# Moving the third spread of row shifts, a key load and the lead work across a stage boundary

**Profiler page.** One profiled execution on the slowest core, in us unless ns is written; L12 is line 12 of the kernel. 1 busy time (PEld: TensorE's weight loads), 2 busy tenths in 40 slices (PEclk: granted clock), 3 DMA queues, 4 the chain that ended last, 5 costly groups with the idle time before them and its releaser, 6 DMA issues. The chain is left out here.

```text
span 2323.3 us, 49625 instructions
## 1 busy us (share of the span) xinstructions
PE 2235.4 (96%) x18768; PEld 1629.6 (70%) x18768; DVE 1817.7 (78%) x2806; ACT 1543.6 (66%) x2751; POOL 1189.8 (51%) x1070
## 2 busy tenths in 40 slices
PE   8999999996999999999999999999999999988995
PEld 6888878873666666666666666666666676776774
DVE  4454434564999999999999999999999999756776
ACT  4333223424888888888888888888888888853231
POOL 1000001113777777777777777777777777841000
PEclk9999999997999999999999999999999999999997
DMA  7554336452222222221223222222122222255330
GB/s 258 156 184 153 121 104 187 151 112 90 45 45 59 62 58 46 53 67 49 55 45 75 45 59 45 74 47 59 45 72 49 59 45 44 54 158 158 92 97 29
DMA packets 330748, 197.87 MB, mean 85 GB/s; under 512 B 180580, under 2 KB 293380, under 8 KB 330532
## 3 DMA queue, kind: packets, MB, share of 16 engines
q1 hardware_dynamic: 320004, 157.59, 26.0%
q0 software_dynamic: 10528, 37.37, 5.7%
HBM read 128.68 MB, written 66.22 MB: 84 GB/s over the span
## 5 line engine op out<-in xcount | busy, mean ns | idle before, releaser
L951 POOL TENSOR_TENSOR probs_t<-probs,probs_t 128x512 f16<-128x512 f32 (+1 forms) x960 | 1105.5, 1159 | 423.2 <-ACT probs_t L1077 404.6
L1068 ACT ACTIVATE probs<-scores_below,score_scales 128x512 f32<-128x512 f32 (+1 forms) x960 | 686.3, 715 | 215.3 <-DVE scores_below L1135 208.3
L1022 PE MATMUL scores_t<-queries_pair,keys_pair 128*128 128x512 f16 (+1 forms) x2880 | 783.7, 382 | 27.7 <-PEq L264 14.1
L1040 PE MATMUL out_acc<-values_hi,probs_t 128*128 128x129 f16 (+1 forms) x7680 | 808.1, 220 | 1.2 <-POOL probs_t L951 1.2
L1040 PEld LDWEIGHTS out_acc<-values_hi,probs_t 128*128 128x128 f16 (+1 forms) x7680 | 623.9, 97 | 112.6 <-POOL probs_t L951 1.5
L1040 PE MATMUL out_acc<-values_lo,probs_t 128*128 128x128 f16 (+1 forms) x3840 | 701.5, 218 | 0.0
L1135 DVE TENSOR_TENSOR scores_below<-scores_t,row_shifts_all 128x512 f32<-128x512 f32 (+1 forms) x960 | 644.4, 675 | 57.5 <-PE scores_t L1022 57.3
L1077 ACT ACTIVATE probs_t<-probs 128x512 f16<-128x512 f32 (+1 forms) x960 | 588.9, 614 | 0.0
L190 DVE TENSOR_REDUCE piece_mins<-lead_scores 128x1 f32<-128x1024 f32 x488 | 543.7, 1114 | 32.6 <-PE lead_scores L182 28.0
L1040 PEld LDWEIGHTS out_acc<-values_lo,probs_t 128*128 128x128 f16 (+1 forms) x3840 | 377.4, 98 | 111.7 <-issue 0.4
L1022 PEld LDWEIGHTS scores_t<-queries_pair,keys_pair 128*128 128x128 f16 (+1 forms) x2880 | 258.0, 99 | 265.9 <-DVE scores_below L1135 47.4
(11 more groups left out here) (181 smaller groups left out, 1978.8 us busy)
## 6 DMA issues: line engine op xcount, KB each, us to landing
queries_scratch<-q_rows SPq DMA_DIRECT2D x32, 512.0 KB, 3.0
queries_pair<-queries_scratch SPq DMA_DIRECT2D x128, 128.0 KB, 4.4
row_shifts_all<-row_shift_scratch SPq DMA_DIRECT2D x64, 256.0 KB, 4.5
heads_scratch<-out_rows_turned SPq DMA_DIRECT2D x256, 64.0 KB, 3.8
raw_area<-heads_scratch SPq DMA_DIRECT2D x64, 256.0 KB, 2.7
fresh_area<-keys_scratch SPq DMA_DIRECT2D x16, 929.0 KB, 7.1
values_scratch<-kv_slots SPq DMA_DIRECT2D x56, 256.0 KB
fresh_area<-values_scratch SPq DMA_DIRECT2D x16, 896.0 KB
```

What stands on the lines that cost most here:

```text
L951: nc.gpsimd.tensor_tensor(pt[0:n, g % 2, c, LO, :], pe_[0:n, m % ERING, :], pt[0:n, g % 2, c, HI, :], ALU.subtract).then_inc(lo_done, 1)
L1022: last = nc.tensor.matmul(sc[0:n, m % SRING, :], ks[:, j % 2, a, c * P:c * P + n], sh.queries_of(g)[:, b, :], start=k == 0, stop=k == 2)
L1040: last = nc.tensor.matmul(oacc[:, n % 2, 0:cols], pt[0:r, g % 2, c, p, u * P:(u + 1) * P], rhs[0:r, j % 2, c, 0:cols], start=c == 0 and te ...
L1068: nc.scalar.activation(pe_[0:n, m % ERING, :], dt[0:n, m % DRING, :], ACT.Exp, scale=sh.score_scale[0:n, B + b:B + b + 1]).then_inc(e_done, 1)
```

**Starting point.**

| what | value |
|---|---|
| measured time, median of 3 | 2320.02 us (2319.81 to 2324.64) |
| the profiled execution's own time | 2325.28 us |
| its span | 2323.3 us |
| PE (TensorE) busy | 2235.4 us, 96% |
| DVE (VectorE) busy | 1817.7 us, 78% |
| ACT (ScalarE) busy | 1543.6 us, 66% |
| POOL (GpSimd) busy | 1189.8 us, 51% |

**Task.**

```python
# B = 4, 256 tokens, width 512; 32 query heads, 4 key/value heads, head size 128
h = layernorm(x)                                  # (4, 256, 512)
hidden = concat([ctx (4, 1601, 512), h], axis=1)  # 1857 keys
q = (h @ Wq).reshape(b, 256, 4, 8, 128)
k = (hidden @ Wk).reshape(b, 1857, 4, 128)
v = (hidden @ Wv).reshape(b, 1857, 4, 128)
attn = softmax(einsum('bqhgd,bkhd->bhgqk', q, k) / sqrt(128))
x = x + einsum('bhgqk,bkhd->bqhgd', attn, v).reshape(b, 256, 4096) @ Wo
x = x + quantized_swiglu_ffn(layernorm(x))
```

**Change tried.**

- The 12 lead units move from the last 12 query heads (20 to 31) to heads 19 to 30.
- Two spreads stay among the query heads; the third becomes the first thing that SyncE does in the attention.
- The keys of the second key/value head are loaded after the query stores of heads 18 and 19, and no longer at the attention's start. Their part of the area is free once the first head's keys are converted, which SyncE waits for.
- The queries of group 3 are loaded together with those of groups 0 to 2, and no longer at the attention's start. The first loads wait for the stores of four pairs of heads in place of three.
- In project, the loop of TensorE over pairs of heads has 9 rounds in place of 10, and heads 18 to 31 are written out.

```diff
--- before.py
+++ after.py
@@ -87,6 +87,7 @@
         self.score_scale = sb("score_scales", 2 * B, F32)
         self.o_ld, self.o_st = [sem(f"heads_loaded{p}") for p in range(2)], [sem(f"o_stored{p}") for p in range(2)]
         self.q_ld = [sem(f"q_loaded{p}") for p in range(QRING)]
+        self.k_ld = sem("k_loaded")
         self.k_first, self.v_ld = sem("first_k_loaded"), sem("v_loaded")
         self.k_hi, self.k_lo, self.v_hi, self.v_lo = (sem(s) for s in ("k_hi", "k_lo", "v_hi", "v_lo"))
         self.pad_zero, self.ones_made, self.lift_done = sem("values_pad_zeroed"), sem("ones_made"), sem("lift_done")
@@ -117,7 +118,7 @@
         return self.keys[:, n * 4 * HID:(n + 1) * 4 * HID] if n < 4 else self.queries[:]
 
 
-FIRST_LOADS = 2 + UPFRONT
+FIRST_LOADS = 2 + QRING
 
 
 def first_load(sp, sh, n, k_scr, v_scr, q_scr):
@@ -319,7 +320,7 @@
         SCALES_AT = 11
         PLAIN = SCALES_AT // 2
         KEYS_AT, VALUES_AT = SCALES_AT + 3, SCALES_AT + 4
-        LEADS_AT = HEADS - UPFRONT * UNITS
+        LEADS_AT = HEADS - 1 - UPFRONT * UNITS
 
         def k_part(h):
 
@@ -331,7 +332,7 @@
 
         def unit(h):
 
-            return h - LEADS_AT if h >= LEADS_AT else None
+            return h - LEADS_AT if 0 <= h - LEADS_AT < UPFRONT * UNITS else None
         AT = {0: 0, 1: 4, 2: 8, XB: 12}
         TAIL_AT = H_B * (B + 1)
 
@@ -480,7 +481,7 @@
             sp.wait_ge(o_done, OUTS * (B + 1))
             sp.wait_ge(xt_copied, B + 1)
             for par in range(2):
-                sp.wait_ge(q_st[par], 16 * (UPFRONT + 1))
+                sp.wait_ge(q_st[par], 16 * (QRING + 1))
             for n in range(2):
                 first_load(sp, sh, n, k_scr, v_scr, q_scr)
             store_queries(4)
@@ -488,9 +489,12 @@
                 first_load(sp, sh, n, k_scr, v_scr, q_scr)
             for t in range(5, HEADS // 2):
                 store_queries(t)
-                g = (unit(2 * t + 1) or 0) // UNITS
-                if unit(2 * t + 1) == UNITS * g + UNITS - 1:
-                    spread_of(sp, sh, r_scr, g)
+                if t == (KEYS_AT + KSTEPS) // 2:
+                    sp.wait_ge(sh.k_lo, KSTEPS)
+                    sp.dma_start(sh.kraw, k_scr[0, 1]).then_inc(sh.k_ld, 16)
+                for g in range(LEAD):
+                    if 2 * t + 1 == LEADS_AT + UNITS * (g + 1):
+                        spread_of(sp, sh, r_scr, g)
 
         @block.scalar
         def _(act):
@@ -854,11 +858,12 @@
                     pe.wait_ge(wq_lo, 2 * t + (par + 3))
                     for half in range(2):
                         q_half(t, par, half)
-            for h in range(LEADS_AT, HEADS):
+            for h in range(LEADS_AT // 2 * 2, HEADS):
                 pe.wait_ge(wq_lo, h + 3)
                 for half in range(2):
                     q_half(h // 2, h % 2, half)
-                    lead_piece(nc, pe, sh, sa, unit(h), half)
+                    if unit(h) is not None:
+                        lead_piece(nc, pe, sh, sa, unit(h), half)
 
 
 ALL = GROUPS * UNITS
@@ -891,7 +896,7 @@
         sc = stack.enter_context(nc.psum_tensor("scores_t", [P, SRING, 512], F32))
         oacc = stack.enter_context(nc.psum_tensor("out_acc", [P, 2, 512], F32))
 
-        k_ld, v_ld = sem("k_loaded"), sh.v_ld
+        k_ld, v_ld = sh.k_ld, sh.v_ld
         q_ld = sh.q_ld
         k_hi, k_lo, v_hi, v_lo = sh.k_hi, sh.k_lo, sh.v_hi, sh.v_lo
         mb_ld, ev_done = sh.mb_ld, sh.ev_done
@@ -985,10 +990,9 @@
                     sp.dma_start(o_scr[g].rearrange("(j d) (u i q) -> i d u j q", d=SQUARE, u=UNITS, q=SQUARE)[i],
                                  obt[i * SQUARE:(i + 1) * SQUARE, g % 2].rearrange("d (u j q) -> d u j q", u=UNITS, q=SQUARE)).then_inc(o_st[g % 2], 16)
 
-            load_k(1)
+            spread_of(sp, sh, r_scr, LEAD)
             for par in range(2):
                 sp.wait_ge(sh.q_st[par], 16 * (HEADS // 2 + 1))
-            load_q(3)
             for i in range(GROUPS + 1):
                 if 3 < i + 3 < GROUPS:
                     load_q(i + 3)
```

**Forecast.** TensorE was taken as all but full on both sides, its idle time between lost outright. Gains 11.5 + 2 + 1.5 + 1 = 16 us, less 1 for loads, gave 2305 us, range 2301 to 2311.

**Outcome.** Run time went down by 0.62%.

The changed kernel takes 2306.41 us (median of 4, 2306.15 to 2308.21) against 2321.81 us for the kernel before (median of 4): ratio 0.9938, 95% interval 0.9922 to 0.9954. The medians are 15.4 us apart. The profiled execution took 2306.15 us, its span is 2304.2 us; that of before took 2325.28 us, so the two traces lie 19.1 us apart. Some 3.5 us of that is only the distance of the profiled execution of before from its median.

The account below looks back on a forecast made before the run.

Parts of the forecast that it names:

- The hand-over shortens by 11.5 us: Between query heads and attention: nothing follows SyncE's last query store, so the attention starts near 539.6, 11.5 us gained.
- The second head's keys no longer come late, 2 us: Early attention: keys loaded among the query heads are there in time, ending ScalarE's 2.0 us wait; 2 us gained.
- The granted clock falls less after a short gap, 1 us: First 24 us of the attention: the granted clock, 0.73 before, should fall less after a short gap; 1 us gained.
- Each remaining spread starts 2.2 us sooner, 1.5 us: Query heads: shifts ready one head earlier, each spread about 2.2 us sooner, with query stores queued behind; 1.5 us gained.
- The loads among the query stores cost 1 us: Query heads: key and query loads now lie among the query stores; 1 us taken off the gain.
- The third spread ahead of the value load is harmless: Attention's start: the third spread goes ahead of the value load but is needed only two groups later; no cost counted.
- The strongest way to the other side: Query heads and attention's start: held-up query stores and late instructions, over 20 us together, some 2325 us; slower given 0.02.

**Why the prediction was right in time, and which of its terms were off.**

The prediction was 2305 us, 2301 to 2311, and the time is 2306.41 us. **The main cause of the gain is one wait.** Before, SyncE ended the query stage with a transposed store of 512 four-byte shifts, waited 9.4 us for it to complete, and only then let the attention begin, with TensorE idle for 14.06 us. In the changed kernel the wait runs beside the attention and TensorE idles for 2.57 us. With only this store and the load behind it moved and all else as before, the idle time was 4.14 us and the kernel took 2312.76 us against 2323.82: 11.1 us, of a whole gain of 15.4 us and, timed a second time, 19.9 us.

- *The hand-over shortens by 11.5 us.* Right: 14.06 - 2.57 = 11.49 us. It has two parts. With the spread moved alone it is 14.06 - 4.14 = 9.9 us; the last 1.6 us come from the last query head, which no longer has lead work for VectorE: with only the leads put back in the changed kernel, the idle time was 4.14 us again. The order matters: with only the leads moved, the idle time stayed at 13.64 us, since a store issued earlier still has to complete.
- *The second head's keys no longer come late, 2 us.* Right. ScalarE's wait of 2.03 us is gone, and the first group, from its first scores to its first product, takes 20.4 us in place of 23.0. These 2.6 us hold the next term too. With the loads alone moved the group took 20.6 us and the kernel 2320.53 us against 2323.82, a gain that its interval does not make certain. Loading the keys early was not the only way: with only the spread moved, which also puts off the value load behind it, the keys landed in 5.0 us in place of 6.9 and ScalarE did not wait either.
- *The granted clock falls less after a short gap, 1 us.* This step is not borne out. Between the two traces it looks right: 0.79 in place of 0.74 over the attention's first 24 us, and the first 15 matmuls take 5.17 us in place of 6.28. But the same 15 matmuls in four traces (the kernel before, the changed one, only the spread moved, only the leads moved; timelines of TensorE) show no order by the gap:

```profile
551.12 6.28 PE L1022 MATMUL scores_t<-queries_pair,keys_pair 128*128 128x512 f16 x15 [14.06 <-PEq L264]
536.73 5.17 PE L1026 MATMUL scores_t<-queries_pair,keys_pair 128*128 128x512 f16 x15 [2.57 <-PEq L265]
544.83 6.13 PE L1023 MATMUL scores_t<-queries_pair,keys_pair 128*128 128x512 f16 x15 [4.14 <-PEq L264]
549.91 5.21 PE L1023 MATMUL scores_t<-queries_pair,keys_pair 128*128 128x512 f16 x15 [13.64 <-PEq L264]
```

After 4.14 us of idle time they took 6.13 us, and the clock over the first 24 us was 0.74 as before; after 13.64 us they took 5.21 us, at 0.79 as in the changed kernel. What sets the clock there stays open, and the 1.1 us are not shown to come from the change.

- *Each remaining spread starts 2.2 us sooner, 1.5 us.* The direction was right, and this term of the sum was mis-sized: it was set from how much sooner the spreads start, and not from what TensorE lost. Measured from the first query matmul (346.9 us before, 348.4 after), the first transposed store goes out only 1.1 us sooner (138.7 and 137.6 us after it). But TensorE's two stops of 2.41 and 0.60 us shrink to one of 0.25 us, 2.8 us less, and the 12 matmuls after the first stop, at a lowered clock before (granted 0.76 from 505 to 512 us), take 3.09 us in place of 4.44. From their first to their last matmul the query heads take 185.8 us in place of 190.2: 4.4 us. The clock part is not steady: with the spread moved alone a stop of 2.51 us had no lowered clock behind it (1.00 from 510 to 517 us). With only the leads moved, the first stop was 0.33 us and the kernel took 2319.92 us against 2323.54: 3.6 us.
- *The loads among the query stores cost 1 us.* Not so. ScalarE did wait 4.00 us for a query store behind the first loads, but TensorE worked through it, in one unbroken run of 39.6 us. If anything the loads gained there: with them alone moved, TensorE's first stop behind a spread was 1.25 us, and the query heads took 186.9 us. Why, these runs do not tell.
- *The third spread ahead of the value load is harmless.* It is: in the first 220 us of the changed kernel's attention no engine waits for a transfer. The place matters for what stands around it: with the key load issued 0.4 us ahead of that same store at the attention's start, ScalarE waited 6.51 us for the keys, and the kernel took 2310.04 us against 2323.82.
- *The strongest way to the other side: the added loads hold up query stores and ScalarE, and the attention's instructions arrive late, over 20 us together.* It did not come. The attention's first matmul stands 0.2 us behind SyncE's first issue in it (536.53 and 536.73 us), as it did before (550.92 and 551.12), so its instructions are not late after a short gap either.

From the first query matmul to the attention's first product the time fell from 227.2 to 208.7 us, 18.5 us: 11.5 at the hand-over, 2.6 in the first group, 4.4 in the query heads. The two spans lie 19.1 us apart, as the changed execution reached its first query matmul 1.5 us later and was 2.1 us shorter behind the first product; no run ties that to an edit. The medians lay 15.4 us apart, and 19.9 us when the changed kernel was timed a second time (2303.67 against 2323.54 us), so a gain of 15 to 20 us is as close as these executions fix it: already the first query matmul, ahead of all that was changed, starts anywhere from 346.9 to 352.9 us in the eight traces. That the forecast gain of 15 us met the 15.4 us so closely is therefore in part luck: its hand-over was right, but the two terms for the query heads, 1.5 less 1, stand against 4.4 us in the traces. The main cause does not depend on this scatter, since the idle time is 13.6 to 14.7 us in the three traces that keep the spread in the query stage, and 2.6 to 4.1 us in the five that do not.

**What to carry to other kernels.**

At the end of a stage, look for the engine whose program ends last and ask what it waits for: here SyncE, which computes nothing, held the four other engines for a 2 KB store whose result was needed only two groups later (a group takes some 23 us: 1489 us for 64). A store, wait and load of that kind belongs behind the stage boundary, where others work. A load that is needed at once is safer well ahead of a store of scattered small elements than right in front of it: issued 0.4 us ahead, the 929 KB key load cost a wait of 6.51 us, though this was seen in one trace only. For a wait further up in a chain, follow it to the bounding engine: a new 4.00 us wait of ScalarE cost nothing, while one of 4.20 us behind a spread stopped TensorE for 2.41 us.

**What the runs showed of the hardware.**

- A transposed store of 512 elements of 4 bytes had its packets through in about 0.4 us, and SyncE, waiting for it, could go on only 9.1 to 11.3 us after issuing it, over the first three such stores of each of the eight traces. The transfer engines were silent for 8 us of the 9.4 us shown. Where the time goes in it stays open: no run stored the same shifts in another layout.
- The completion of another transfer can be late together with it; one trace shows this. The 929 KB key load landed in 6.9 us in the kernel before, with no small store behind it, and in 10.8 us with the small store issued 0.4 us behind it, although the last packets were through by about 540.5 us and ScalarE could start on the keys only at 545.91. The Trainium skill, "DMA: Bandwidth & Descriptors", section "Queues, rings and completion order", states that a semaphore increment lands only after every earlier write of its transfer engine, across queues. The late landing fits this if the small writes were ahead of the keys' increments on the engines, an order that no trace here shows. It does not always happen: with two query loads between the keys and the small store, which was then issued 1.4 us behind, ScalarE did not wait for the keys at all, and with only the leads moved a 512 KB query store issued 0.4 us ahead of the third small store landed in 3.0 us, while the small store held SyncE for 10.7 us.
